# A vision-tower kernel on 8 cores: the identity by a transfer of its own, the embedding bias added in PSUM, the positions as loaded

## The chip, the cores and the metric

One Trainium2 chip. The kernel runs on all 8 cores, each on 2 of the 16 images, with no traffic between cores. The metric is the device time of the slowest core in microseconds (us); a program that starts all cores is timed a few times and the median is given.

## The reference, cut to what matters

For each image x (128 x 512, cut into 1024 patches of 8 x 8 = 64 numbers):

```
h  = patches @ W.T + b + pos_embed                      # (1024, 64)
n  = layernorm(h)
k  = headnorm(n) * k_w + k_b ;  v = headnorm(n) * v_w + v_b      # 8 heads of 8 numbers
kv = sum over tokens of k x v / 1024                    # 8x8 for each head
h2 = h + (n @ kv per head + n)
x3 = layernorm(h2)
moe = top-2 of 16 experts, softmax weights, relu(x3 @ w1 + b1) @ w2 + b2
out = h2 + layernorm(x3 + moe) * gamma + beta
```

`headnorm` subtracts a head's mean and divides by its standard deviation (7 in the denominator) plus 1e-5.

## The kernel before, in words

Everything is float32 and is written out by hand for each engine: SP and ScalarE issue the loads, and TensorE, VectorE (DVE), ScalarE (ACT) and GpSimd (POOL) each run one list of instructions in order, with semaphores between them. k is the image of a core (0 or 1). Tokens lie on 128 partitions, 8 blocks of 64 channels along the row; two blocks are a pair of 128 columns.

The start, which the change touches. SP issues `tok_w` (weights, with the bias repeated on all rows), `pos`, `xin[1]`, a bias row for k and v, `w2`, `w1`, and after a wait for a memset `b2` and `centre`. ScalarE issues `xin[0]` and `per_row`, waits until `xin[0]` has landed, and then issues `fixed` and `vectors`. `fixed_sb` holds the identity (`eye`), the mask for `am`, `eyes_n`, the experts' numbers and a row of e. TensorE runs dummy matmuls of a block of ones (`keep_busy`, 128 x 128, in a bank that nobody reads), then the embedding: `embed(k)` has 2 halves, each of 2 matmuls of 176 columns (48 columns of head sums and centred head sums, 128 of the embedding) into a bank of its own. More dummies follow, and then `turn_tokens(0)`, the four transposes of the centred tokens `hcen[0]` with `eye`; it waits for `fixed_in`. Then dummies, `gram(0)` (tokens times tokens), `times_v`, `times_k` (which uses `eyes_n` and `eye`), and the attention matrix `am`, which VectorE masks out of `keys_bank` with `mask_n`.

POOL adds the bias to the positions in two halves (`add_bias_to_positions`, into `posb`), and VectorE adds `posb` to the embedding in PSUM (`add_position`, writes `h`), subtracts head means (`center_heads`, `hc`), sums squares and so on to `naug` (`normalise_heads`), then does the same for image 1; `scale_means` writes `hmc`. POOL's `center_tokens(k)` makes `hcen[k]` of `hc` and `hmc`. VectorE's list is fixed: its work for image 1 stands in front of `attention_matrix(0)`. ScalarE squares, takes roots, and scales `eye` by the norms' weights (`kv_diagonals`).

Behind `am` come, on the path to the expert layer: attention, statistics, `xn`, `turn_x`, gate logits, the choice of experts, and 64 hidden tiles (L1078) with 32 chunks of output products (L1093) in an order that interleaves both images.

fp32 matmuls appear in the profile as two instructions each.

Of the kernel before, what the change touches and what calls it, by code (L numbers as in the profile page):

```python
# [8 lines left out]
ALU = mybir.AluOpType  # L9
ACT = mybir.ActivationFunctionType  # L10
AX_X = mybir.AxisListType.X

P = 128
# [40 lines left out]

EYE, MASK, EYES, EXPERT, EULER = 0, P, 2 * P, 3 * P, 3 * P + NE
FIXED = EULER + T
# [22 lines left out]

def tower(nc, patches, tok_w, pos, vectors, kv_bias, per_row, w1, w2, b2, fixed, centre, out):  # L80
    with ExitStack() as ctx:
        def sb(name, shape, dt=F32):
            return ctx.enter_context(nc.sbuf_tensor(name, shape, dt))
# [5 lines left out]
        def sem(name):  # L89
# [3 lines left out]
        fixed_sb = sb("fixed_sb", [P, FIXED])  # L93
        eye = fixed_sb[:, EYE:EYE + P]
        mask_n = fixed_sb[:, MASK:MASK + P]
# [15 lines left out]
        wsum, whm, tokb = embed_w[:, SUMS:CENTRED], embed_w[:, CENTRED:EMBED], embed_w[:, BIAS:BIAS + C]  # L111
        pos_in_sb, posb = sb("pos_in_sb", [P, T * C]), sb("posb", [P, T * C])
        pos_sums, psum_h, ptsum, pos8 = (
# [52 lines left out]
            sem(x) for x in ("wt_in", "fixed_in", "vectors_in", "per_row_in", "pos_in", "w1_in", "w2_in", "b2_in"))  # L166
        k_bias_in, centre_in = sem("k_bias_in"), sem("centre_in")
        loaded = [sem(f"loaded{k}") for k in range(B)]
        stored = sem("stored")
        eps_ready, ones_ready, zero_ready = (sem(x) for x in ("eps_ready", "ones_ready", "zero_ready"))  # L170
        wsum_ready, wtsum_ready, whm_ready, posb_ready, pos_sums_ready, psum_ready, ptsum_ready, pos8_ready = (
            sem(x) for x in ("wsum_ready", "wtsum_ready", "whm_ready", "posb_ready", "pos_sums_ready", "psum_ready",
                             "ptsum_ready", "pos8_ready"))
# [116 lines left out]
        @block.sync  # L290
        def _(sp):
            sp.dma_start(embed_w[:, EMBED:], tok_w[:, :]).then_inc(wt_in, 16)
            sp.dma_start(pos_in_sb[:, :], pos[:, :]).then_inc(pos_in, 16)
            sp.dma_start(xin[1][:, :], patches[1, :, :]).then_inc(loaded[1], 16)
            sp.dma_start(kvaug[C:C + 1, :], kv_bias.unsqueeze(0)).then_inc(k_bias_in, 16)
            sp.dma_start(w2f[:, :], w2[:, :]).then_inc(w2_in, 16)
            sp.dma_start(w1f[:, :], w1[:, :]).then_inc(w1_in, 16)
            sp.wait_ge(zero_ready, 1)
            sp.dma_start(b2f[0:NE, :], b2[:, :]).then_inc(b2_in, 16)
            sp.dma_start(centre_sb[:, :], centre[:, :]).then_inc(centre_in, 16)  # L300
            sp.wait_ge(res_ready, 1)
            sp.dma_start(out[0, :, :], res[0][:, :]).then_inc(stored, 16)
            sp.wait_ge(end_res_pool, 1)
            sp.dma_start(out[B - 1, :, columns_of(0)], res[B - 1][:, columns_of(0)]).then_inc(stored, 16)
            sp.wait_ge(end_res_ready, len(PARTS) - 1)
            rest = slice(columns_of(1).start, W)
            sp.dma_start(out[B - 1, :, rest], res[B - 1][:, rest]).then_inc(stored, 16)
            sp.wait_ge(stored, 16 * (B + 1))

        @block.gpsimd  # L310
        def _(pool):
# [4 lines left out]
            nc.gpsimd.memset(b2f[:, :], 0.0).then_inc(zero_ready, 1)  # L316

            def add_bias_to_positions(half):
                pool.wait_ge(pos_in, 16)
                pool.wait_ge(wt_in, 16)  # L320
                nc.gpsimd.tensor_tensor(blocks(posb)[:, half * TT:(half + 1) * TT],  # L321
                                        blocks(pos_in_sb)[:, half * TT:(half + 1) * TT],
                                        tokb.unsqueeze(1).to_broadcast([P, TT, C]), ALU.add).then_inc(posb_ready, 1)

# [58 lines left out]

            add_bias_to_positions(0)
            add_bias_to_positions(1)
            center_tokens(0)
# [35 lines left out]
        def _(act):  # L422
            act.dma_start(xin[0][:, :], patches[0, :, :]).then_inc(loaded[0], 16)
            act.dma_start(per_row_sb[:, :], per_row[:, :]).then_inc(per_row_in, 16)
            act.wait_ge(loaded[0], 16)
            act.dma_start(fixed_sb[:, :], fixed[:, :]).then_inc(fixed_in, 16)
            act.dma_start(vectors_sb[:, :], vectors.unsqueeze(0).to_broadcast([P, VECTORS])).then_inc(vectors_in, 16)
            act.wait_ge(eps_ready, 1)
# [40 lines left out]
            def kv_diagonals():  # L469
                act.wait_ge(fixed_in, 16)  # L470
                for n in range(2):
# [108 lines left out]
        def _(dve):  # L580
# [13 lines left out]
            def sum_positions():  # L594

                dve.wait_ge(pos_in, 16)
                nc.vector.tensor_reduce(pos_sums[:, :], heads(pos_in_sb), AX_X, ALU.add).then_inc(pos_sums_ready, 1)
                dve.wait_ge(pos_sums_ready, 1)
# [12 lines left out]
            def add_position(k, half):  # L611
                dve.wait_ge(embedded, 2 * k + half + 1)
                dve.wait_ge(posb_ready, half + 1)
                nc.vector.tensor_tensor(pairs(h[k])[:, pairs_of(half)], embedding(k, half, EMBED, P),
                                        pairs(posb)[:, pairs_of(half)], ALU.add).then_inc(h_ready, 1)

# [206 lines left out]

            sum_embedding_weights()
            sum_positions()
            add_position(0, 0)
            sum_heads(0, 0)
# [127 lines left out]
        def _(pe):  # L955
            def keep_busy(bank, n):

                for _ in range(n):
                    nc.tensor.matmul(bank[:, 0:P], ones[:, :], ones[:, :], start=True, stop=True)  # L959

            def embed(k):

                pe.wait_ge(loaded[k], 16)
                pe.wait_ge(wt_in, 16)
                pe.wait_ge(whm_ready, 1)
                for half in range(2):
                    for i in range(HALF_PAIRS):
                        last = nc.tensor.matmul(embed_bank[k][half][:, i * PAIR:(i + 1) * PAIR],  # L968
                                                xin[k][:, pair_of(half * HALF_PAIRS + i)], embed_w[:, 0:PAIR],
                                                start=True, stop=True)  # L970
                    last.then_inc(embedded, 1)

            def turn_tokens(k):
                pe.wait_ge(fixed_in, 16)
                pe.wait_ge(hcen_ready, k + 1)
# [23 lines left out]
            def times_k(k):  # L999

                if k == 1:
                    pe.wait_ge(t_copied, 2)
# [138 lines left out]
            pe.wait_ge(ones_ready, 1)  # L1141
            keep_busy(hid[3], 6)
            embed(0)
            embed(1)
            keep_busy(hid[3], 3)
            turn_tokens(0)
# [5 lines left out]
            turn_tokens(1)  # L1152
            keep_busy(py, 15)
            turn_x(0, 0)
# [119 lines left out]
```

## Time and profile before

| | |
|---|---|
| median of 3 timed runs | 113.66 us (112.64 to 114.49) |
| the profiled execution | 112.2 us |
| its span, first to last instruction of the slowest core (core 2) | 110.4 us |
| spans of the eight cores | 108.0 to 110.4 us |
| PE busy | 97.4 us (88%) |
| DVE busy | 71.3 us (65%) |
| POOL busy | 51.9 us (47%) |
| ACT busy | 39.7 us (36%) |
| DMA | 3.47 MB, mean 31 GB/s |

Busy times are of core 2. Outside the span lie 1.8 us of start and end. The order of work is fixed, so the end moves with whichever chain of waits reaches it last, and the busy shares alone say little. Times in the rows below are microseconds from the span's start, unless marked ns.

### The profile page before, as it was taken

What the parts mean: (1) busy time and instruction counts of PE and PEld (TensorE: products, weight loads), DVE (VectorE), ACT (ScalarE), POOL (GpSimd) and SP (SyncE); (2) the same over time, 40 slices, a digit from 0 to 9 for tenths busy, and PEclk for the clock granted to TensorE, in tenths of its full rate; (3) what the DMA queues carried; (4) which work ended last, traced back from release to release, by engine and by line L of the source; (5) the groups of instructions that cost most, each with busy time, mean ns of one, the idle gap of its engine ahead of it and who ended that gap; (6) DMA issues with size and microseconds to landing.
All of it is one profiled execution on the core that took longest, in us unless ns stands there. A gap on an engine that the chain in (4) does not pass through costs nothing.

```text
span 110.4 us, 1645 instructions; the slowest of 8 cores (108.0 to 110.4 us)
## 1 busy us (share of the span) xinstructions
PE 97.4 (88%) x508; PEld 51.0 (46%) x508; DVE 71.3 (65%) x238; ACT 39.7 (36%) x99; POOL 51.9 (47%) x54
## 2 busy tenths in 40 slices
PE   6699088896898999999999999999999999989920
PEld 6589087895644533532335334333533233237810
DVE  0278950699789797999935988544727554345282
ACT  0064053221198520403595020640531862240380
POOL 2051237000060999999520293467814678922250
PEclk9999958999999999999999999999999999999998
DMA  1898600000000000000000000000000002000002
GB/s 30 228 313 284 168 7 0 6 0 0 0 0 0 0 0 0 0 0 9 0 3 0 0 0 0 3 6 0 0 0 0 0 0 95 0 0 6 0 0 98
DMA packets 1915, 3.47 MB, mean 31 GB/s; under 512 B 369, under 2 KB 1138, under 8 KB 1778
## 3 DMA queue, kind: packets, MB, share of 16 engines
q1 hardware_dynamic: 1330, 2.79, 8.7%
q10 hardware_dynamic: 576, 0.57, 1.7%
q8 instruction: 4, 0.07, 0.2%
q14 instruction: 5, 0.04, 0.1%
HBM read 2.84 MB, written 0.52 MB: 30 GB/s over the span
## 4 chain that ended last, share of the span: by engine, by line
PE 69%; DMA 12%; DVE 11%; ACT 2%; issue 2%; POOL 2%; DVEq 0%
PE hid L1078 26%; PE py L1093 15%; PE m L1093 11%; DMA fixed_sb<-in_fixed 9%; DMA xin<-in_patches 3%; PE m L1129 2%; PE m L1042 2%; PE py L959 2%; DVE xn L727 2%; POOL egap L363 2%; DVE h L698 1%; PE m L1054 1%; DVE halves L705 1%; PE py L989 1%; PE hid L980 1%
## 5 line engine op out<-in xcount | busy, mean ns | idle before, releaser
L801 DVE SCALAR_TENSOR_TENSOR hg<-hid,nb,gt 128x512 f32<-128x512 f32 x35 | 25.4, 745 | 19.3 <-PE hid L1078 9.1
L1078 PE MATMUL hid<-xs,w1f 64*128 64x512 f32 x128 | 34.6, 622 | 0.0
L381 POOL TENSOR_TENSOR hg<-rl,gt 128x512 f32<-128x512 f32 x21 | 27.3, 1315 | 14.5 <-ACT rl L499 11.2
L499 ACT ACTIVATE rl<-hid,per_row_sb 128x512 f32<-128x512 f32 x21 | 14.4, 687 | 28.6 <-PE hid L1078 28.3
L1078 PEld LDWEIGHTS hid<-xs,w1f 64*128 64x128 f32 x128 | 11.8, 185 | 18.2 <-issue 11.4
L1093 PE MATMUL py<-hg,w2f 128*64 128x512 f32 (+1 forms) x80 | 17.4, 560 | 0.0
L1093 PE MATMUL m<-hg,w2f 128*64 128x512 f32 (+1 forms) x80 | 13.9, 473 | 0.0
L363 POOL TENSOR_TENSOR egap<-fixed_sb,gap 128x8 f32<-128x8 f32 x2 | 3.3, 1652 | 18.7 <-DVE gap L745 18.7
L1093 PEld LDWEIGHTS py<-hg,w2f 128*64 128x64 f32 x80 | 5.0, 136 | 9.0 <-issue 6.4
L1093 PEld LDWEIGHTS m<-hg,w2f 128*64 128x64 f32 x80 | 4.7, 136 | 7.6 <-issue 7.2
L795 DVE SCALAR_TENSOR_TENSOR hg<-hg,nb,gt 128x512 f32<-128x512 f32 x5 | 6.8, 1401 | 0.0
L959 PE MATMUL py<-ones 128*128 128x128 f32 x46 | 6.7, 300 | 0.0
L959 PEld LDWEIGHTS py<-ones 128*128 128x128 f32 x46 | 6.3, 217 | 0.0
L381 POOL TENSOR_TENSOR hg<-hg,gt 128x512 f32<-128x512 f32 x3 | 4.2, 1423 | 3.7 <-ACT gt L492 3.7
L499 ACT ACTIVATE hg<-hid,per_row_sb 128x512 f32<-128x512 f32 x8 | 4.7, 704 | 2.3 <-PE hid L1078 2.3
L329 POOL TENSOR_TENSOR hcen<-hc,hmc 128x512 f32<-128x512 f32 x2 | 2.1, 1072 | 6.6 <-DVE hmc L644 6.6
L959 PE MATMUL hid<-ones 128*128 128x128 f32 x18 | 4.0, 401 | 1.0 <-POOL ones L312 1.0
L959 PEld LDWEIGHTS hid<-ones 128*128 128x128 f32 x18 | 3.8, 311 | 1.0 <-POOL ones L312 1.0
L980 PE MATMUL hid<-fixed_sb,hcen 128*128 128x128 f32 x4 | 1.1, 435 | 3.2 <-DMA fixed_sb<-in_fixed 3.2
L321 POOL TENSOR_TENSOR posb<-pos_in_sb,embed_w 128x256 f32<-128x256 f32 x2 | 1.5, 762 | 5.2 <-DMA pos_in_sb<-in_pos 5.2
L968 PE MATMUL hid<-embed_w,xin 128*128 128x176 f32 x8 | 2.7, 518 | 1.0 <-DVE embed_w L590 1.0
L492 ACT ACTIVATE gt<-m 128x512 f32<-128x512 f32 x3 | 1.7, 595 | 4.7 <-PE m L1054 4.7
(147 smaller groups left out, 122.6 us busy)
## 6 DMA issues: line engine op xcount, KB each, us to landing
w1f<-in_w SPq DMA_DIRECT2D x1, 1024.0 KB, 11.1
w2f<-in_w SPq DMA_DIRECT2D x1, 512.0 KB, 6.5
xin<-in_patches ACTq DMA_DIRECT2D x1, 256.0 KB, 3.4
pos_in_sb<-in_pos SPq DMA_DIRECT2D x1, 256.0 KB, 5.1
xin<-in_patches SPq DMA_DIRECT2D x1, 256.0 KB, 5.7
out<-res SPq DMA_DIRECT2D x1, 256.0 KB, 2.0
out<-res SPq DMA_DIRECT2D x2, 128.0 KB, 1.8
fixed_sb<-in_fixed ACTq DMA_DIRECT2D x1, 204.0 KB, 10.0
```

The source lines that it names most:

```text
L363: nc.gpsimd.tensor_tensor(egap[k][:, :], euler, gap[k][:, :], ALU.pow).then_inc(egap_ready, 1)
L381: nc.gpsimd.tensor_tensor(hg[g % HRING][:, :], relued(g)[:, :], gt[k][n][:, :], ALU.mult).then_inc(gated_pool, 1)
L499: nc.scalar.activation(relued(g)[:, :], hid[g % GROUP][:, :], ACT.Relu, bias=b1s[:, c:c + 1]).then_inc(relu_done, 1)
L727: last = nc.vector.tensor_scalar(xn[0][:, block_of(t)], h2[0][:, block_of(t)], stats2[0][:, t, 0:1], rstd2[0][:, t:t + 1], ALU.subtract, A ...
L795: nc.vector.scalar_tensor_tensor(hg[g][:, :], hg[g][:, :], nb1[:, c:c + 1], gt[k][n][:, :], ALU.add, ALU.mult).then_inc(gated_dve, 1)
L801: nc.vector.scalar_tensor_tensor(hg[g % HRING][:, :], hid[g % GROUP][:, :], nb1[:, c:c + 1], gt[k][n][:, :], ALU.max, ALU.mult).then_inc(g ...
L959: nc.tensor.matmul(bank[:, 0:P], ones[:, :], ones[:, :], start=True, stop=True)
L968: last = nc.tensor.matmul(embed_bank[k][half][:, i * PAIR:(i + 1) * PAIR], xin[k][:, pair_of(half * HALF_PAIRS + i)], embed_w[:, 0:PAIR], ...
L1042: last = nc.tensor.matmul(logit_bank[k][:, j * 2 * NE:(j + 1) * 2 * NE], xs[k][:, pair_of(j)], gate_w, start=True, stop=True)
L1078: nc.tensor.matmul(hid[(g + n) % GROUP][:, :], w1f[rows, pair_of(c)], xs[k][rows, :], start=True, stop=True).then_inc(s_done, 1)
L1093: last = nc.tensor.matmul(y[n * C:(n + 1) * C, 0:columns.stop - columns.start], w2f[:, block_of(c)], hg[(g + n) % HRING][:, columns], star ...
L1129: last = nc.tensor.matmul(m[0][:, pair_of(j)], yt[k][:, pair_of(j)], centre_sb[:, :], start=True, stop=True)
```

## The change

`eye` is taken out of `fixed` and loaded by a transfer of its own (`eye_in`, 64 KB) from ScalarE's queue, which now issues `xin[0]`, a row `tok_b` (352 numbers, the bias in the places of the embedding's columns, zeros elsewhere), `eye`, `per_row` and `fixed` with no wait between them. `vectors` goes to SP's queue, behind `w1`. Before the embedding's matmuls, TensorE writes the bias into each of the image's two banks with a one-row matmul (ones, 1 x 128, by `tok_b`, 1 x 352), and the embedding accumulates on top. VectorE adds the positions as loaded, so POOL's two additions go; the first addition stands ahead of the sums of positions in VectorE's list. What waited for `fixed_in` to use `eye` waits for `eye_loaded`; `times_k` waits for `fixed_in`. Dummies: 4 for 6, 6 for 3, 17 for 15.

```diff
-EYE, MASK, EYES, EXPERT, EULER = 0, P, 2 * P, 3 * P, 3 * P + NE
+MASK, EYES, EXPERT, EULER = 0, P, 2 * P, 2 * P + NE
...
-def tower(nc, patches, tok_w, pos, vectors, kv_bias, per_row, w1, w2, b2, fixed, centre, out):
+def tower(nc, patches, tok_w, tok_b, pos, vectors, kv_bias, per_row, w1, w2, b2, eye_in, fixed, centre, out):
...
         fixed_sb = sb("fixed_sb", [P, FIXED])
-        eye = fixed_sb[:, EYE:EYE + P]
+        eye_sb = sb("eye_sb", [P, P])
+        eye = eye_sb[:, :]
...
         wsum, whm, tokb = embed_w[:, SUMS:CENTRED], embed_w[:, CENTRED:EMBED], embed_w[:, BIAS:BIAS + C]
-        pos_in_sb, posb = sb("pos_in_sb", [P, T * C]), sb("posb", [P, T * C])
+        pos_sb, tok_b_sb = sb("pos_sb", [P, T * C]), sb("tok_b_sb", [1, HALF_PAIRS * PAIR])
...
             sem(x) for x in ("wt_in", "fixed_in", "vectors_in", "per_row_in", "pos_in", "w1_in", "w2_in", "b2_in"))
-        k_bias_in, centre_in = sem("k_bias_in"), sem("centre_in")
+        k_bias_in, centre_in, eye_loaded, tok_b_in = (
+            sem(x) for x in ("k_bias_in", "centre_in", "eye_loaded", "tok_b_in"))
...
         eps_ready, ones_ready, zero_ready = (sem(x) for x in ("eps_ready", "ones_ready", "zero_ready"))
-        wsum_ready, wtsum_ready, whm_ready, posb_ready, pos_sums_ready, psum_ready, ptsum_ready, pos8_ready = (
-            sem(x) for x in ("wsum_ready", "wtsum_ready", "whm_ready", "posb_ready", "pos_sums_ready", "psum_ready",
+        wsum_ready, wtsum_ready, whm_ready, pos_sums_ready, psum_ready, ptsum_ready, pos8_ready = (
+            sem(x) for x in ("wsum_ready", "wtsum_ready", "whm_ready", "pos_sums_ready", "psum_ready",
...
             sp.dma_start(embed_w[:, EMBED:], tok_w[:, :]).then_inc(wt_in, 16)
-            sp.dma_start(pos_in_sb[:, :], pos[:, :]).then_inc(pos_in, 16)
+            sp.dma_start(pos_sb[:, :], pos[:, :]).then_inc(pos_in, 16)
...
             sp.dma_start(w1f[:, :], w1[:, :]).then_inc(w1_in, 16)
+            sp.dma_start(vectors_sb[:, :], vectors.unsqueeze(0).to_broadcast([P, VECTORS])).then_inc(vectors_in, 16)
...
-            def add_bias_to_positions(half):
-                pool.wait_ge(pos_in, 16)
-                pool.wait_ge(wt_in, 16)
-                nc.gpsimd.tensor_tensor(blocks(posb)[:, half * TT:(half + 1) * TT],
-                                        blocks(pos_in_sb)[:, half * TT:(half + 1) * TT],
-                                        tokb.unsqueeze(1).to_broadcast([P, TT, C]), ALU.add).then_inc(posb_ready, 1)
-
...
-            add_bias_to_positions(0)
-            add_bias_to_positions(1)
...
             act.dma_start(xin[0][:, :], patches[0, :, :]).then_inc(loaded[0], 16)
+            act.dma_start(tok_b_sb[:, :], tok_b.rearrange("(o j) w -> o (j w)", o=1)).then_inc(tok_b_in, 16)
+            act.dma_start(eye, eye_in[:, :]).then_inc(eye_loaded, 16)
             act.dma_start(per_row_sb[:, :], per_row[:, :]).then_inc(per_row_in, 16)
-            act.wait_ge(loaded[0], 16)
             act.dma_start(fixed_sb[:, :], fixed[:, :]).then_inc(fixed_in, 16)
-            act.dma_start(vectors_sb[:, :], vectors.unsqueeze(0).to_broadcast([P, VECTORS])).then_inc(vectors_in, 16)
...
             def kv_diagonals():
-                act.wait_ge(fixed_in, 16)
+                act.wait_ge(eye_loaded, 16)
...
                 dve.wait_ge(pos_in, 16)
-                nc.vector.tensor_reduce(pos_sums[:, :], heads(pos_in_sb), AX_X, ALU.add).then_inc(pos_sums_ready, 1)
+                nc.vector.tensor_reduce(pos_sums[:, :], heads(pos_sb), AX_X, ALU.add).then_inc(pos_sums_ready, 1)
...
                 dve.wait_ge(embedded, 2 * k + half + 1)
-                dve.wait_ge(posb_ready, half + 1)
+                dve.wait_ge(pos_in, 16)
                 nc.vector.tensor_tensor(pairs(h[k])[:, pairs_of(half)], embedding(k, half, EMBED, P),
-                                        pairs(posb)[:, pairs_of(half)], ALU.add).then_inc(h_ready, 1)
+                                        pairs(pos_sb)[:, pairs_of(half)], ALU.add).then_inc(h_ready, 1)
...
             sum_embedding_weights()
+            add_position(0, 0)
             sum_positions()
-            add_position(0, 0)
...
+            def embedding_bias(bank):
+                nc.tensor.matmul(bank[:, 0:HALF_PAIRS * PAIR], ones[0:1, :], tok_b_sb[:, :], start=True, stop=False,
+                                 skip_group_check=True)
+
...
-                pe.wait_ge(loaded[k], 16)
-                pe.wait_ge(wt_in, 16)
-                pe.wait_ge(whm_ready, 1)
                 for half in range(2):
+                    pe.wait_ge(tok_b_in, 16)
+                    embedding_bias(embed_bank[k][half])
+                for half in range(2):
+                    if half == 0:
+                        pe.wait_ge(loaded[k], 16)
+                        pe.wait_ge(wt_in, 16)
+                        pe.wait_ge(whm_ready, 1)
...
                                                 xin[k][:, pair_of(half * HALF_PAIRS + i)], embed_w[:, 0:PAIR],
-                                                start=True, stop=True)
+                                                start=False, stop=i == HALF_PAIRS - 1, skip_group_check=True)
...
             def turn_tokens(k):
-                pe.wait_ge(fixed_in, 16)
+                pe.wait_ge(eye_loaded, 16)
...
+                pe.wait_ge(fixed_in, 16)
...
             pe.wait_ge(ones_ready, 1)
-            keep_busy(hid[3], 6)
+            keep_busy(hid[3], 4)
...
             embed(1)
-            keep_busy(hid[3], 3)
+            keep_busy(hid[3], 6)
...
             turn_tokens(1)
-            keep_busy(py, 15)
+            keep_busy(py, 17)
...
+    bias_row = np.zeros((HALF_PAIRS, PAIR), np.float32)
+    bias_row[:, EMBED:EMBED + P] = np.tile(np.asarray(L0_tok_b), 2)
+
...
     fixed = np.zeros((P, FIXED), np.float32)
-    fixed[:, EYE:EYE + P] = np.eye(P)
...
         "tok_w": np.concatenate([tok_w, np.broadcast_to(np.asarray(L0_tok_b), (P, C))], axis=1),
+        "tok_b": bias_row,
...
         "b2": np.asarray(L0_ffn_b2),
+        "eye": np.eye(P, dtype=np.float32),
```

## Rows read from the trace of the kernel before

**Rows 1.** The page's chain that ended last, core 2, by line.
```profile
PE hid L1078 26%; PE py L1093 15%; PE m L1093 11%; DMA fixed_sb<-in_fixed 9%; DMA xin<-in_patches 3%; PE m L1129 2%; PE m L1042 2%; PE py L959 2%; DVE xn L727 2%; POOL egap L363 2%; DVE h L698 1%; PE m L1054 1%; DVE halves L705 1%; PE py L989 1%; PE hid L980 1%
```

**Rows 2.** The same chain in order of time: start, duration (us), what.
```profile
4.19 10.04 DMA fixed_sb<-in_fixed
...
14.27 1.12 PE hid L980 x4
...
17.09 1.12 PE py L989 x16
...
19.69 0.30 DVE am L688
```

**Rows 3.** Cores: span and mean granted TensorE clock.
```profile
core 1: 108.0 us, clock 0.978
core 2: 110.4 us, clock 0.980
...
core 6: 109.1 us, clock 0.996
```

**Rows 4.** Timeline of VectorE, `am`, core 1, then core 6 (start, duration).
```profile
17.27 0.29 DVE L688 TENSOR_TENSOR am<-hid,fixed_sb 128x128 f32<-128x128 f32 x1 [1.39 <-PE hid L1005]
...
18.38 0.29 DVE L688 TENSOR_TENSOR am<-hid,fixed_sb 128x128 f32<-128x128 f32 x1 [2.28 <-PE hid L1005]
```

**Rows 5.** Timeline of TensorE, core 1: first embedding and first transposes.
```profile
5.08 1.43 PE L968 MATMUL hid<-embed_w,xin 128*128 128x176 f32 x8 [1.15 <-DVE embed_w L590]
...
13.29 0.66 PE L980 MATMUL hid<-fixed_sb,hcen 128*128 128x128 f32 x4 [1.58 <-DMA fixed_sb<-in_fixed]
```

**Rows 6.** Timeline of TensorE, core 6: dummies and first transposes.
```profile
10.74 1.49 PE L959 MATMUL hid<-ones 128*128 128x128 f32 x6
14.40 0.66 PE L980 MATMUL hid<-fixed_sb,hcen 128*128 128x128 f32 x4 [2.17 <-DMA fixed_sb<-in_fixed]
```

**Rows 7.** Timeline of TensorE, core 2.
```profile
0.99 2.93 PE L959 MATMUL hid<-ones 128*128 128x128 f32 x12 [0.99 <-POOL ones L312]
4.90 2.69 PE L968 MATMUL hid<-embed_w,xin 128*128 128x176 f32 x8 [0.97 <-DVE embed_w L590]
...
9.93 1.10 PE L959 MATMUL hid<-ones 128*128 128x128 f32 x6
14.27 1.12 PE L980 MATMUL hid<-fixed_sb,hcen 128*128 128x128 f32 x4 [3.23 <-DMA fixed_sb<-in_fixed]
...
21.46 3.51 PE L959 MATMUL py<-ones 128*128 128x128 f32 x30
25.42 0.44 PE L1032 MATMUL hid<-fixed_sb,xn 128*128 128x128 f32 x2 [0.44 <-DVE xn L727]
```

**Rows 8.** Windows, core 2: busy by engine (instructions), granted clock, DMA share, GB/s.
```profile
14.00:15.00 1.00, 0.73 (x4) 0.74 (x5) 0.99 (x5) 0.75 (x3) 0.00 (x0) 0.50 0.01 4
```

**Rows 9.** DMA issues, core 2: KB each, us from issue to landing.
```profile
xin<-in_patches ACTq DMA_DIRECT2D x1, 256.0 KB, 3.4
pos_in_sb<-in_pos SPq DMA_DIRECT2D x1, 256.0 KB, 5.1
...
fixed_sb<-in_fixed ACTq DMA_DIRECT2D x1, 204.0 KB, 10.0
...
per_row_sb<-in_per_row ACTq DMA_DIRECT2D x1, 25.0 KB, 5.3
```

**Rows 10.** Timeline of POOL, core 2.
```profile
6.32 1.48 POOL L321 TENSOR_TENSOR posb<-pos_in_sb,embed_w 128x256 f32<-128x256 f32 x2 [5.18 <-DMA pos_in_sb<-in_pos]
10.61 1.07 POOL L329 TENSOR_TENSOR hcen<-hc,hmc 128x512 f32<-128x512 f32 x1 [2.81 <-DVE hmc L644]
```

**Rows 11.** Timeline of VectorE, core 2.
```profile
6.27 0.69 DVE L597 TENSOR_REDUCE pos_sums<-pos_in_sb 128x64 f32<-128x512 f32 x1 [1.52 <-DMA pos_in_sb<-in_pos]
...
7.15 0.42 DVE L614 TENSOR_TENSOR h<-hid,posb 128x256 f32<-128x256 f32 x1
...
15.19 0.19 DVE L644 TENSOR_SCALAR hmc<-hm 128x64 f32<-128x64 f32 x1
```

## The prediction

> **What bounds the kernel now.** First comes the chain of work that ended last. Summed by line [rows 1], over half of it is matmuls of the expert layer (L1078, L1093), work that the change leaves alone. Its one other large piece is a transfer: `fixed_sb`, 9% of the span. In order of time [rows 2] that transfer is issued at 4.19, lands at 14.23 and releases the four transposes of batch 0's tokens (L980); four dummies, the Gram products (L989, 17.09) and two small products follow, and the attention matrix `am` (L688) starts at 19.69. So the stretch to look at is the one before 19.7 us, and I need to know whether time saved there survives to the end.
>
> The other cores answer that. Three of them [rows 3, 4]: `am` starts at 17.27, 18.38 and 19.69 on cores 1, 6 and 2, and their spans are 108.0, 109.1 and 110.4. Each span less its `am` is 90.7. Whatever moves `am` moves the end by as much, over 2.4 us at least.
>
> Then, why core 2 is the late one. On cores 1 and 6 the transposes take 0.66 us and follow at 13.29 and 14.40 [rows 5, 6]; from there to `am` is 4.0 us on both. On core 2 the distance is 5.4 (14.27 to 19.69), because TensorE had run out of work at 11.03 [rows 7] and is granted 0.50 of its clock at 14, the 1.2 GHz level [rows 8]. So the late transfer costs twice: the wait, and 1.4 us of slow clock behind it.
>
> **The change, part by part.** Every sum is of the instant at which `am` starts, in the profiled execution.
>
> *Identity by its own early transfer.* The transposes, and ScalarE's diagonals, no longer wait for 204 KB that land 10.0 us after issue, but for 64 KB issued at about 1.6, third on ScalarE's queue (issues there are some 0.43 apart). The nearest rows [rows 9] are `xin` (256 KB, 3.4 us), and 25 KB of `per_row`, queued second, which needed 5.3 and so landed at 6.5. The identity takes that place and should be in by 6 to 8; bounds are 4.2 (when `xin` lands) and 9. Both are far ahead of its use. `per_row` is then behind it, at 7 to 9; the first squares of ScalarE stand behind it in order, and they wait for VectorE until 9.6 by the sum below, so this is hidden with half a microsecond to spare. `fixed_sb`, now 140 KB, is first wanted by the product with `eyes_n` (about 15.5) and the mask in `am`. It is issued near 2.6 instead of 4.19, so even its present 10 us land it at 12.6. `vectors` moves to SP's queue, ahead of `b2` and `centre`, whose issues slip by about 1 us; all three are wanted at 27 us or later. `pos` (landed at 6.27) now shares the DMA engines with the identity; I allow it 0 to 0.5 us, which the later `h` below covers.
>
> What is late next is POOL's `hcen(0)`, issued at 10.61 for 1.07 us, done at 11.68 on core 2 [rows 10]. With nothing else changed the transposes would start there, and `am` at 11.7 + 4.0 = 15.7.
>
> *Bias in PSUM.* Four one-row matmuls of 352 columns are added, two ahead of each embedding, both banks of a batch first. Their moving columns are as many as those of a half embedding (2 x 176). A batch's embedding lasts 2.69 us at the low clock [rows 7], some 2.45 without the drain of its last matmul; so a batch's two bias matmuls cost 2.45 us there, and about 1.2 at the high clock (core 1's first embedding took 1.43 against 2.69 [rows 5]). No row has a one-row matmul; from below the bound is nothing, as for matmuls hidden while `xin` is under way, from above 2.45. I take 2.45, since the six dummies ahead of them took 2.93 us, 0.49 each [rows 7], the low level, and four will raise the clock no sooner. The Trainium skill, page TensorE: Matmul & The Clock Gate, section Step-by-step of its Part 2, has the same view, that streaming costs the moving columns and the number of rows does not matter, which speaks against this edit: a bias row is no cheaper than a full product.
>
> They start when the bias row lands: second on ScalarE's queue, behind `xin`, which landed at 4.17 on core 2. The row needs one engine's share of that to be over, so I take 3.9, bounds 3.3 and 4.6. The Trainium skill, page DMA: Bandwidth & Descriptors, section Anatomy of one DMA, gives transfers of the GpSimd path some 2 us of fixed cost, whatever their size; issued at 1.17 and if that held here, the row would land at 3.2, and by it, as an estimate, the sum below would be 0.7 lower.
>
> First half of the embedding is then readable at 3.9 + 2.45 + 1.25 + 0.15 (drain) = 7.75.
>
> *Positions as loaded.* POOL loses two additions (1.48 us from 6.32 [rows 10]), which nothing else on it was waiting behind. VectorE loses nothing: the same instructions run in a new order, with `h` first [rows 11]. Before, the row began at 6.27, when `pos` landed, with the sums of positions. Now the first instruction waits for the embedding, and the sums stand behind it although their data is there. So VectorE's whole row moves from 6.27 to 7.75, 1.5 us later. From its start to the end of `hcen(0)` is 11.68 - 6.27 = 5.4, hence 13.15. The row's last piece for this stretch, `hmc(1)`, ends at 15.38 + 1.5 = 16.9, which is before `am` and so no bound.
>
> *Dummies.* After the embeddings stand six instead of three. TensorE's load from 3.9 on is 4 x 2.45 + 6 x 0.43 = 12.4 us at the low clock, to 16.3; where the clock rises halfway, as on core 2 within the dummies at 9.93 (1.10 us for three [rows 7]), it ends at 10.5 + 2.9 = 13.4, with an earlier rise from 11.7. So TensorE arrives about when `hcen(0)` does, with no gap like the 3.2 us one [rows 7], and the clock should stay up. The two more dummies ahead of the first `turn_x` cost 0.47 (15 of them take 3.51 [rows 7]); they ended at 24.97, that is `am` + 5.3, and now end at `am` + 5.75, while `xn` released the step at `am` + 5.7 (25.42). So they are hidden to within a tenth; without that cover they cost 0.5.
>
> *Sum.* Transposes at 13.2, `am` at 13.2 + 4.0 = 17.15 on core 2. Cores whose `xin` lands last (some 0.25 later) give 17.4, and the slowest core decides: span 17.4 + 90.7 = 108.1, against 110.4. That is 2.3 us off. The profiled execution took 112.2 with a span of 110.4, so 109.9. It was faster than all three timed runs, whose median is 113.66; I carry the difference over unchanged: 113.66 - 2.3 = 111.3 or 111.4, and I say 111.3.
>
> **Rivals.**
> A, *the bias is hidden.* The row lands near 3.3 and the clock comes up early, as on core 1 before its first embedding. Then VectorE starts near 6.4, transposes at 11.8 to 12.4, `am` at 15.8 to 16.4, limited too by `hmc(1)` at 15.5 to 16: 3.3 to 3.9 us off, 110.0. For it: core 1's 1.43 us. Against: that followed six dummies, and now there are four and a pause.
>
> B, *the slow clock stays.* TensorE finishes early, idles before `hcen(0)`, and the transposes meet the low level again: 13.2 + 5.4 = 18.6 on some core, or the clock rises only as late as on core 6 (three dummies still took 1.49 there from 10.74 [rows 6]), and TensorE reaches the transposes at 14.3, `am` at 18.3. Gain 1.1 to 1.4: 112.4. For it: with eight cores, one such core is enough. Against: a gap of at most 1.5 us, and cores 1 and 6 kept the high clock over gaps of 1.6 and 2.2 [rows 5, 6].
>
> C, *slower.* The bias and dummies in front of the transposes keep TensorE busy at the low clock all through: if one-row matmuls do not raise it, the queue runs until 16.3, and `am` is at 16.3 + 4.0 to 5.4 = 20.3 to 21.7, so 0.6 to 2.0 us slower, 114.9. It decides as soon as TensorE reaches the transposes after 15.7. Speaks for it that 4.9 of the 12.4 us are one-row work which no row shows; against, that the clock rose within a busy stretch on each of the three cores of these rows.
>
> D, *nothing changes*, because something behind `am` takes the time back. The three spans [rows 3] speak against it, below 17.3 us nothing does.
>
> **How the numbers follow.** The forecast has 0.5, A 0.15, B 0.2, C 0.1, D 0.05. The forecast's own range, 110.4 to 112.2, comes from the row's landing (3.3 to 4.6) and 0.5 for `pos`. Left out below is the better half of A with luck beyond it, above the worse half of C: 109.7 to 114.0. A measurement of this kernel tells about 2% from no change, 2.27 us, that is 111.39: half of the forecast's chance lies below it, and most of A with a little of B, 0.45 together. Same: the other half, the rest of B and D, 0.45. Slower by 2% (over 115.9) needs C at its worst; with what I can't see, 0.1 stands for it.
>
> **What would show it.** In the profile after: the identity landing before 9; first bias matmul at 3.7 to 4.4 and 0.6 us for each of its instructions; first `h` at about 7.75 and not 7.15; transposes at 13.2, 0.66 us long, granted clock 1.00 from 12 to 20; `am` at 17.2 to 17.4; span less `am` again 90.7. I am wrong if `h` begins before 7 (A), if a core shows 0.50 between 12 and 18 (B), if the transposes wait for TensorE's own queue (C), or if the 90.7 grows (D).

## The result, and the profile after

The changed kernel takes 114.37 us (median of 10 runs, 113.95 to 114.86); the kernel before, run beside it, 113.8 (10 runs, 111.85 to 114.94). The ratio is 1.0153 with an interval of 1.0101 to 1.0204: slower, by 1 to 2%. The ratio leaves disturbed runs out, several of them of the kernel before, so it is larger than the quotient of the two medians, 1.005. The forecast was 111.3, with a range that ended at 114.0, so it was wrong, in its sign and in its range. What came about is its rival C.

The profiled execution took 114.42 us with a span of 112.6, that is 2.2 more than the span before [rows 3]. Read in the order of the prediction, first the page's chain by engine and by line (core 3).

```profile
PE 78%; DVE 11%; DMA 3%; ACT 2%; issue 2%; POOL 2%; ACTq 0%; DVEq 0%
PE hid L1081 26%; PE py L1096 15%; PE m L1096 11%; DMA tok_b_sb<-in_tok_b 3%; PE hid L956 2%; PE m L970 2%; PE hid L970 2%; PE m L956 2%; PE hid L953 2%; PE m L1132 2%; PE m L1045 2%; DVE xn L721 1%; POOL egap L359 1%; DVE h L692 1%; PE m L1057 1%
```

`fixed_sb`, 9% of the chain before [rows 1], is gone. In its place stand the small bias row and five groups of TensorE: bias (L956) and embedding (L970) of both batches, and the dummies (L953). In order of time, the same chain (start, duration, what):

```profile
1.17 3.17 DMA tok_b_sb<-in_tok_b
4.38 2.71 PE hid L956 x4
7.09 2.65 PE hid L970 x8
9.74 2.64 PE m L956 x4
12.38 2.65 PE m L970 x8
15.03 2.56 PE hid L953 x12
17.59 0.85 PE hid L982 x4
```

There is no gap in it: from 4.38 to 17.59, 13.2 us, nothing but TensorE's own queue holds the transposes (L982). Before, they were released by a transfer at 14.23 [rows 2]. The timeline of TensorE on the same core says the same, and shows the sizes (the bracket is the idle time before a group and its releaser).

```profile
0.99 2.07 PE L953 MATMUL hid<-ones 128*128 128x128 f32 x8 [0.99 <-POOL ones L315]
4.38 2.71 PE L956 MATMUL hid<-tok_b_sb,ones 1*128 1x352 f32 x4 [1.32 <-DMA tok_b_sb<-in_tok_b]
7.03 2.71 PE L970 MATMUL hid<-embed_w,xin 128*128 128x176 f32 x8
9.67 2.71 PE L956 MATMUL m<-tok_b_sb,ones 1*128 1x352 f32 x4
12.31 2.72 PE L970 MATMUL m<-embed_w,xin 128*128 128x176 f32 x8
14.82 2.77 PE L953 MATMUL hid<-ones 128*128 128x128 f32 x12
17.38 1.06 PE L982 MATMUL hid<-eye_sb,hcen 128*128 128x128 f32 x4
```

An embedding of 2.7 us is one at 1.2 GHz; core 1 showed 1.43 for the same at 2.4 GHz [rows 5]. So the whole queue ran at the lower level on this core, and so did the dummies: 2.77 us for twelve records, which take 1.50 at the higher level (first experiment below). The second embedding takes 2.71 or 2.72 us on all eight cores. On cores 1, 4, 5 and 7 the clock rises within the dummies behind it (1.75 to 2.34 us), which have 128 rows again. The other engines of core 3 (VectorE, POOL, VectorE) were ready long before:

```profile
8.60 0.42 DVE L608 TENSOR_TENSOR h<-hid,pos_sb 128x256 f32<-128x256 f32 x1 [3.83 <-PE hid L970]
...
13.12 1.07 POOL L325 TENSOR_TENSOR hcen<-hc,hmc 128x512 f32<-128x512 f32 x1 [11.98 <-DVE hmc L638]
...
21.84 0.29 DVE L682 TENSOR_TENSOR am<-hid,fixed_sb 128x128 f32<-128x128 f32 x1 [3.96 <-PE hid L1008]
```

`hcen(0)` is done at 14.19, 3.2 us before the transposes begin. And `am`, at 19.69 before [rows 2], starts at 21.84, with the end following as it did. The cores' spans:

```profile
core 3: 112.6 us, clock 0.991
...
core 7: 110.3 us, clock 0.999
```

112.6 - 21.84 = 90.8; on core 7 `am` starts at 19.54, and 110.3 - 19.54 = 90.8. Before it was 90.7 on three cores. On core 6 alone it is 91.3; there the granted clock averages 0.66 from 30 to 35 us, and 1.00 on the other cores. So the account closes on core 3: the transposes are 3.1 us later (14.27 to 17.38), the way from them to `am` is 1.0 us shorter (5.4 to 4.5, as the clock rises around the end of the transposes here), together 2.2.

The transfers did what they were to do (KB, us from issue to landing):

```profile
eye_sb<-in_eye ACTq DMA_DIRECT2D x1, 64.0 KB, 5.8
per_row_sb<-in_per_row ACTq DMA_DIRECT2D x1, 25.0 KB, 6.4
```

Issued at 1.80, the identity is in at 7.6, some ten microseconds ahead of its use; `fixed_sb`, issued at 2.67, took 10.1 and was in at 12.8.

### The profile page after: what moved, and what is told of

It is laid out like the page before. It is cut to its first block, busy times and chain, and to the rows that moved or that the text cites. A ratio compares the mean times of both kernels' runs of the same rounds, so it can differ in the third digit from the quotient of the medians.

```text
span 112.6 us, 1672 instructions; the slowest of 8 cores (110.3 to 112.6 us)
## 1 busy us (share of the span) xinstructions
PE 102.9 (91%) x522; PEld 53.7 (48%) x522; DVE 71.4 (63%) x238; ACT 39.7 (35%) x99; POOL 50.4 (45%) x52
## 4 chain that ended last, share of the span: by engine, by line
PE 78%; DVE 11%; DMA 3%; ACT 2%; issue 2%; POOL 2%; ACTq 0%; DVEq 0%
PE hid L1081 26%; PE py L1096 15%; PE m L1096 11%; DMA tok_b_sb<-in_tok_b 3%; PE hid L956 2%; PE m L970 2%; PE hid L970 2%; PE m L956 2%; PE hid L953 2%; PE m L1132 2%; PE m L1045 2%; DVE xn L721 1%; POOL egap L359 1%; DVE h L692 1%; PE m L1057 1%
## 5 line engine op out<-in xcount | busy, mean ns | idle before, releaser
L493 ACT ACTIVATE rl<-hid,per_row_sb 128x512 f32<-128x512 f32 x21 | 14.4, 686 | 28.6 <-PE hid L1081 28.2
L1096 PE MATMUL py<-hg,w2f 128*64 128x512 f32 (+1 forms) x80 | 17.4, 560 | 0.0
L953 PE MATMUL py<-ones 128*128 128x128 f32 x50 | 6.4, 278 | 0.0
L953 PEld LDWEIGHTS py<-ones 128*128 128x128 f32 x50 | 6.1, 198 | 0.0
L953 PE MATMUL hid<-ones 128*128 128x128 f32 x20 | 4.8, 429 | 1.0 <-POOL ones L315 1.0
L953 PEld LDWEIGHTS hid<-ones 128*128 128x128 f32 x20 | 4.5, 331 | 1.0 <-POOL ones L315 1.0
L956 PE MATMUL hid<-tok_b_sb,ones 1*128 1x352 f32 x4 | 2.7, 829 | 1.3 <-DMA tok_b_sb<-in_tok_b 1.3
L608 DVE TENSOR_TENSOR h<-hid,pos_sb 128x256 f32<-128x256 f32 x2 | 0.8, 424 | 3.8 <-PE hid L970 3.8
L1132 PEld LDWEIGHTS m<-centre_sb,yt 128*128 128x128 f32 x16 | 1.9, 191 | 2.0 <-issue 2.0
## 6 DMA issues: line engine op xcount, KB each, us to landing
w1f<-in_w SPq DMA_DIRECT2D x1, 1024.0 KB, 10.5
fixed_sb<-in_fixed ACTq DMA_DIRECT2D x1, 140.0 KB, 10.1
```

The lines of the kernel that those rows point to most:

```text
L493: nc.scalar.activation(relued(g)[:, :], hid[g % GROUP][:, :], ACT.Relu, bias=b1s[:, c:c + 1]).then_inc(relu_done, 1)
L956: nc.tensor.matmul(bank[:, 0:HALF_PAIRS * PAIR], ones[0:1, :], tok_b_sb[:, :], start=True, stop=False, skip_group_check=True)
L1096: last = nc.tensor.matmul(y[n * C:(n + 1) * C, 0:columns.stop - columns.start], w2f[:, block_of(c)], hg[(g + n) % HRING][:, columns], star ...
L1132: last = nc.tensor.matmul(m[0][:, pair_of(j)], yt[k][:, pair_of(j)], centre_sb[:, :], start=True, stop=True)
```

## The experiments

The theory to test: TensorE's queue is what ends late, and it does so because its clock does not rise while every second group is one-row matmuls. Its rivals: that the queue is too long whatever the clock does (the dummies, above all); that the shorter lead of dummies and the pause behind them keep the clock low; that the moved transfers or VectorE's new order cost the time; and that it is the operands' data, not the rows. Each ratio below is to the kernel before, run beside it on the same chip, with its interval. Unless another is named, the core shown is the slowest.

### The bias taken out

```diff
 for half in range(2):
-    pe.wait_ge(tok_b_in, 16)
-    embedding_bias(embed_bank[k][half])
-for half in range(2):
...
-    start=False, stop=i == HALF_PAIRS - 1, skip_group_check=True)
+    start=True, stop=True)
...
+pe.wait_ge(tok_b_in, 16)      # in turn_tokens
```

The bias row is still loaded. The transposes now wait for it too, but it has long landed by then.

> The changed kernel without its four bias matmuls (the embedding bias is left out of the result). Theory 1: what made the changed kernel slow is TensorE's queue in front of the first transposes, 4 x 2.65 us of bias and embedding and six dummies, nearly all at the low clock, and its half made of one-row matmuls does not raise the clock. Without them the embedding starts at about 4.8, h at about 6.4, the transposes at 11.8 to 12.5, am at 15.8 to 16.6, span about 107 and a ratio of 0.965 to 0.975. Theory 2 (something else in the change, the transfers or the new order on VectorE, costs the time): am stays above 18 and the ratio above 0.99.

Measured: 110.03 us, ratio 0.9693 (0.9616 to 0.9769). TensorE on core 5:

```profile
5.42 2.69 PE L967 MATMUL hid<-embed_w,xin 128*128 128x176 f32 x8 [2.34 <-DVE embed_w L584]
7.90 2.27 PE L967 MATMUL m<-embed_w,xin 128*128 128x176 f32 x8
10.00 1.50 PE L953 MATMUL hid<-ones 128*128 128x128 f32 x12
12.70 0.63 PE L980 MATMUL hid<-eye_sb,hcen 128*128 128x128 f32 x4 [1.20 <-POOL hcen L325]
```

The clock rises inside the second embedding (2.27 us, then 1.50 for the dummies), and the transposes wait for POOL's `hcen`, no longer for TensorE. So the four matmuls cost 4.6 points of the ratio; the slowest span is 5.2 us shorter without them (107.4 against 112.6). That is nearly all of the 5.35 us that they last at the low level, though the 1.20 us of wait that appears here should have covered a part. The lead was four dummies and the pause behind them 2.34 us, longer than with the bias (1.32), and the clock still rose in the queue: neither is enough to keep it down. Nor do the transfers or VectorE's new order make the kernel slow, for both are in this one.

### The same columns, all 128 rows

Each bias matmul is replaced by one of 128 rows with the same 352 columns, in the same place and behind the same wait; it adds 1 instead of the bias. POOL fills the constant first, here and in the next experiment.

```diff
-nc.tensor.matmul(bank[:, 0:HALF_PAIRS * PAIR], ones[0:1, :], tok_b_sb[:, :], ...
+nc.tensor.matmul(bank[:, 0:HALF_PAIRS * PAIR], ones[:, :], rows_sb[:, :], ...   # rows_sb: 1/128
```

> The changed kernel with each bias matmul replaced by one of 128 rows and the same 352 columns (a constant 1/128 in all rows, which adds 1 instead of the bias). Same number of instructions and columns, same wait for the bias row. Theory 1 (one-row matmuls do not raise the clock): the clock rises between 7.5 and 11, the queue ends by 13.6 or so, transposes at 13.6 to 14.3 when hcen is there, am at 17.6 to 18.3, span 108.3 to 109, ratio 0.975 to 0.985. Theory 2 (the clock rises late whatever the rows, because only four dummies lead and there is a pause behind them): transposes at 16 to 17.4 and am at 20 to 21.8 as in the changed kernel, ratio 1.01 to 1.02.

Measured: 110.97 us, ratio 0.9785 (0.9706 to 0.9864). Core 5:

```profile
4.58 2.71 PE L958 MATMUL hid<-rows_sb,ones 128*128 128x352 f32 x4 [1.51 <-DMA tok_b_sb<-in_tok_b]
7.09 2.56 PE L973 MATMUL hid<-embed_w,xin 128*128 128x176 f32 x8
9.43 1.49 PE L958 MATMUL m<-rows_sb,ones 128*128 128x352 f32 x4
10.76 1.36 PE L973 MATMUL m<-embed_w,xin 128*128 128x176 f32 x8
11.95 1.50 PE L955 MATMUL hid<-ones 128*128 128x128 f32 x12
14.23 0.63 PE L985 MATMUL hid<-eye_sb,hcen 128*128 128x128 f32 x4 [0.78 <-POOL hcen L327]
```

This is the forecast's picture: the clock rises within the queue (on all eight cores it is up before the second embedding, 1.36 us), TensorE is done at 13.45 and waits 0.78 us for `hcen`; `am` starts at 17.17 to 18.18. The queue is not too long in columns. The first pair costs 2.71 us with 128 rows as it did with one.

### One row again, with the same constant

The kernel of the last experiment with one row of its operands; it adds 1/128 instead of the bias.

```diff
-ones[:, :], rows_sb[:, :]
+ones[0:1, :], rows_sb[0:1, :]
```

> The kernel of the 128-row run with one thing changed: the same constant 1/128, but only one row of it (ones 1 x 128 by constant 1 x 352), so the data is as regular as there and only the number of rows is that of the changed kernel. Theory 1 (the number of rows decides whether this work raises the clock): as the changed kernel, second embedding still 2.7 us, transposes at 16 to 17.4, am at 19.5 to 21.8, ratio 1.01 to 1.02. Rival (the data, or the extra memset, made the difference): as the 128-row run, am at 17.2 to 18.2, ratio 0.98.

Measured: 114.59 us, ratio 1.0127 (1.003 to 1.0225). Core 5 again, to stand beside the last fence:

```profile
9.27 2.71 PE L958 MATMUL m<-rows_sb,ones 1*128 1x352 f32 x4
11.91 2.72 PE L973 MATMUL m<-embed_w,xin 128*128 128x176 f32 x8
14.42 2.77 PE L955 MATMUL hid<-ones 128*128 128x128 f32 x12
16.98 0.70 PE L985 MATMUL hid<-eye_sb,hcen 128*128 128x128 f32 x4
```

Same operand values, places, columns and number of instructions, and the clock stays at 1.2 GHz through the second embedding on all eight cores; the transposes come 2.75 us later. Between this kernel and the last the rows are all that differs, and with them the value added, 1/128 for 1. It is also as slow as the change itself (1.0153), so the bias's own data plays no part.

### The six dummies behind the embeddings taken out

```diff
 embed(1)
-keep_busy(hid[3], 6)
 turn_tokens(0)
```

> The changed kernel without the six dummies between the embeddings and the first transposes. Theory 1: the queue ends 2.6 us sooner, at about 14.8; hcen is there at 14.2; transposes at about 15 on the core that had 17.4. If the clock is then still low they and the Gram products run at half speed: am at 19 to 20.4, span 109.7 to 111.1, ratio 0.99 to 1.00 to the kernel before. Theory 3 (the dummies only pay with what they cost, since they raise the clock): am at 21 or later, ratio 1.01 or more.

Measured: 112.8 us, ratio 0.9934 (0.9895 to 0.9972). Core 3:

```profile
12.59 2.72 PE L970 MATMUL m<-embed_w,xin 128*128 128x176 f32 x8
15.10 1.06 PE L982 MATMUL hid<-eye_sb,hcen 128*128 128x128 f32 x4
...
20.57 0.29 DVE L682 TENSOR_TENSOR am<-hid,fixed_sb 128x128 f32<-128x128 f32 x1 [2.40 <-PE hid L1008]
```

The transposes are 2.3 us earlier than in the change, but `am` only 1.3 (20.57 against 21.84; at most 20.4 was expected): 5.5 us lie between the two, as on core 2 before, since the clock is now low behind the transposes. So the dummies are a part of the loss, some 2 points of the ratio; even without them the kernel is 2 to 3 points behind what the transfers alone would give (below). They are what the longer queue makes harmful: in the run without the bias they stand in front of a wait of 1.20 us, which covers them.

### Eight leading dummies instead of four

```diff
-keep_busy(hid[3], 4)
+keep_busy(hid[3], 8)
```

> The changed kernel with eight leading dummies instead of four; they end at 4.4 to 4.8, when the bias row lands, so TensorE does not pause. Theory 1: on some cores, perhaps three of eight, the clock is up when the bias matmuls start, so that two of them take 1.35 instead of 2.7, with h at 6.5 to 7; it may fall again during the one-row work. On the others nothing changes, and the slowest core decides: ratio 1.00 to 1.02. Rival (the pause behind four dummies is what kept the clock low): all cores rise, transposes at 13 to 14, ratio 0.98.

Measured: 113.92 us, ratio 1.0106 (0.9999 to 1.0212), which doesn't settle it by time. The cores differ, and they tell more. Core 5, not the slowest:

```profile
0.99 3.72 PE L953 MATMUL hid<-ones 128*128 128x128 f32 x16 [0.99 <-POOL ones L315]
4.64 1.45 PE L956 MATMUL hid<-tok_b_sb,ones 1*128 1x352 f32 x4
6.02 1.46 PE L970 MATMUL hid<-embed_w,xin 128*128 128x176 f32 x8
7.41 2.24 PE L956 MATMUL m<-tok_b_sb,ones 1*128 1x352 f32 x4
9.57 2.72 PE L970 MATMUL m<-embed_w,xin 128*128 128x176 f32 x8
```

and windows of it (TensorE's busy time, then weight loads, VectorE, ScalarE, POOL; granted clock; DMA share; GB/s):

```profile
6.00:7.00 1.00, 1.00 (x7) 0.98 (x7) 0.08 (x1) 0.00 (x0) 0.00 (x0) 1.00 0.81 248
...
8.00:9.00 1.00, 1.00 (x3) 0.35 (x2) 0.90 (x5) 0.00 (x0) 0.00 (x0) 0.50 0.87 295
```

Here the clock is up when the first bias matmul starts (1.45 us) and falls to 0.50 during the second pair, 2.24 us, though TensorE is busy in every microsecond. It fell within the second pair on cores 0, 3 and 6 too (1.80 to 2.06 us); on 3 and 6 it had risen only within the first pair. On core 4 it stayed up, the transposes started at 12.60 and `am` at 16.55; on cores 1, 2 and 7 it did not rise before the dummies behind the embeddings, and `am` started at 20.9 to 21.2. So a longer lead decides on some cores whether the clock comes up ahead of the queue (with four dummies it does on none), but on most of these it does not keep it up. The slowest core sets the time, so a kernel that is fast on one core in eight gains nothing.

### The change's bias with the transfers as before

ScalarE's queue waits for `xin` again ahead of the identity and `fixed_sb`, `vectors` is back on it, `per_row` stands ahead of that wait, and the transposes and the diagonals wait for both.

```diff
+act.wait_ge(loaded[0], 16)
 act.dma_start(eye, eye_in[:, :]).then_inc(eye_loaded, 16)
 act.dma_start(fixed_sb[:, :], fixed[:, :]).then_inc(fixed_in, 16)
...
 pe.wait_ge(eye_loaded, 16)
+pe.wait_ge(fixed_in, 16)
```

> The changed kernel with the transfers put back: ScalarE waits for xin before it issues eye and fixed, vectors behind them, and the transposes and diagonals wait for both. The bias stays in PSUM. Theory 1: the late transfer (14.2) is now hidden behind TensorE's own queue, so am is where the changed kernel has it, 19.5 to 21.8, ratio 1.01 to 1.02; the early identity brought nothing as long as the bias matmuls are there. Rival (both costs add up): am at 22 or later, ratio 1.03 or more.

Measured: 114.68 us, ratio 1.0148 (1.008 to 1.0217), the change's own. Core 3, TensorE, with no wait in front of the transposes, and then the landings:

```profile
15.03 2.77 PE L955 MATMUL hid<-ones 128*128 128x128 f32 x12
17.59 0.88 PE L985 MATMUL hid<-eye_sb,hcen 128*128 128x128 f32 x4
```

```profile
fixed_sb<-in_fixed ACTq DMA_DIRECT2D x1, 140.0 KB, 9.8
eye_sb<-in_eye ACTq DMA_DIRECT2D x1, 64.0 KB, 9.8
```

The identity, issued at 4.60, is in at 14.4 instead of 7.6, `fixed_sb` at 14.8, and it makes no difference: under a queue that ends at 17.4 the early identity is worth nothing.

### The transfers of the change with the bias on POOL

POOL adds the bias to the positions again, VectorE's order and the number of dummies (6, 3 + 1, 15) are as before but for one dummy behind the embeddings; the identity, `per_row`, `fixed_sb` and `vectors` are transferred as in the change, without the bias row ahead of them.

```diff
-act.dma_start(tok_b_sb[:, :], ...).then_inc(tok_b_in, 16)
...
+add_bias_to_positions(0)
+add_bias_to_positions(1)
 center_tokens(0)
...
-keep_busy(hid[3], 4)
+keep_busy(hid[3], 6)
 embed(0)
 embed(1)
-keep_busy(hid[3], 6)
+keep_busy(hid[3], 4)
```

> The kernel before with the transfers of the changed one (identity by its own early transfer, fixed right behind, vectors on SP's queue, no wait for xin on ScalarE), but the bias added on POOL and VectorE's order as before; dummies 6, 4, 15. Theory 1: the transfers are the good half. h at 7.2 to 7.9 as before, hcen at 11.7 to 12.4, transposes there, am at 15.9 to 17.2, span 106.8 to 108, ratio 0.965 to 0.98. Theory 2 (the transfers bring nothing): am no earlier than 18.5, ratio 0.99 to 1.01.

Measured: 109.55 us, ratio 0.9681 (0.9588 to 0.9775), which beats both kernels: 3.2% faster than before, 4.2% than the change by the two medians. The slowest core, 1, TensorE and VectorE, and then its chain on the page:

```profile
5.42 2.69 PE L971 MATMUL hid<-embed_w,xin 128*128 128x176 f32 x8 [1.50 <-DVE embed_w L592]
...
12.18 0.63 PE L983 MATMUL hid<-eye_sb,hcen 128*128 128x128 f32 x4 [1.16 <-POOL hcen L332]
...
16.13 0.29 DVE L690 TENSOR_TENSOR am<-hid,fixed_sb 128x128 f32<-128x128 f32 x1 [0.41 <-PE hid L1009]
```

```profile
PE hid L1082 27%; PE py L1097 16%; PE m L1097 11%; DMA pos_sb<-in_pos 5%; PE m L1133 2%; PE m L1046 2%; POOL egap L366 2%; DVE xn L729 2%; DVE h L700 2%; PE m L1058 1%; DVE halves L707 1%; PE m L992 1%; PE m L1022 1%; POOL hcen L332 1%; ACT sq L522 1%
```

`am` at 16.13, and the span is 107.0, so again 90.9 between them. POOL's additions, which the change took away, cost nothing here: on none of the eight cores does VectorE's row up to `hcen(0)` wait for POOL, and the kernel is level with the one that leaves the bias out altogether (0.9681 and 0.9693). The chain now enters through `pos_sb`.

### No bias, and the sums of positions first

The kernel of the first experiment, bias left out, with VectorE's order of before.

```diff
-add_position(0, 0)
 sum_positions()
+add_position(0, 0)
```

> The run without bias matmuls (bias left out of the result), with VectorE's order as before: the sums of positions ahead of the first h. Theory: in the run without bias the first h started at 6.1 to 7.0 and the sums (0.9 us) behind it, although pos had landed at about the same time as the embedding's first half was done; ahead of it they fill part of that time, so hcen comes 0.3 to 0.9 earlier and am starts at 15.4 to 16.0 instead of 15.8 to 16.65; ratio 0.960 to 0.970. Rival (pos lands after the embedding, so the same instructions start at the same instant in either order): am as in the run without bias, within 0.1, ratio 0.969.

Measured: 109.93 us, ratio 0.9683 (0.9596 to 0.9771), which is the 0.9693 of the other order; `am` starts at 15.77 to 16.95 against 15.81 to 16.65. The gain in `am` that was expected (15.4 to 16.0) is there on one core only, as something else came in. On core 6 VectorE had its first `h` at 6.03, but on ScalarE, in front of the squares, stands this:

```profile
10.03 0.21 ACT L461 ACTIVATE nb<-per_row_sb 128x16 f32<-128x16 f32 x1 [5.43 <-DMA per_row_sb<-in_per_row]
```

`per_row` landed at 10.0, and the squares behind it waited. On five of the eight cores VectorE in turn waits for these squares (0.41 to 2.24 us), and on none in the first experiment; on the other three `pos` lands only at 6.7 to 7.0, about when the first half of the embedding is done. So what the order gains on VectorE is lost again. Core 6 is the slowest for one more reason: `xin[1]` landed at 8.1, and TensorE reached the transposes at 13.02 without a wait. No run has this order with an early `per_row`.

## Why the prediction was wrong

**The step that failed** is this one of the part on dummies: "where the clock rises halfway, as on core 2 within the dummies at 9.93 [...], it ends at 10.5 + 2.9 = 13.4". It took the rise seen in a queue of 128-row embeddings and dummies and carried it over to one in which every second group is one-row matmuls. With 128 rows in those four matmuls the clock rises by the point that the step names (second bias pair 1.49 us), and the kernel takes 110.97 us, 0.9785 of the kernel before, where the forecast's 111.3 was 0.979 of its 113.66. That these two agree so closely is partly luck: `am` came 0.8 later there than the sum had it, and the 1.5 us that the forecast carried over from the profiled execution to the median were 0.2 (110.75 and 110.97). With one row the clock doesn't rise ahead of the last dummies, on any core. The condition under which rival C was to decide, TensorE reaching the transposes after 15.7, was met on every core but the earliest (15.62 on core 7). C put `am` at 20.3 to 21.7 and the cost at 0.6 to 2.0 us; `am` came at 19.54 to 21.84 and the span grew by 2.2. Its chance of 0.1 was too small. What spoke against it, that the clock rose within a busy stretch on each of three cores, was evidence about other work, and the text said so of 4.9 of the 12.4 us. It is also weaker than it reads. On core 6 the six records of 1.49 us [rows 6] have the pace of the low level (twelve take 2.77 there in the change, 1.50 at the high level), so the rise came at their end or behind them. On core 1 the row shows a high clock behind a pause of 1.15 [rows 5]. Of the rows shown only core 2's 1.10 [rows 7] holds a rise in busy work.

**The terms one by one**, on core 3:
- Bias row in at 3.9 (3.3 to 4.6): the eight cores show 3.57 to 4.38. Right; half a microsecond late on core 3.
- 2.45 us per batch and bias, cold: right in kind. The steps of the chain are 2.64 to 2.71, so 0.2 more for each of four groups, 0.8 in all. With the row's 0.5 the cold end of the queue becomes 16.3 + 1.3 = 17.6, the measured 17.59.
- The Trainium skill, page TensorE: Matmul & The Clock Gate, section Step-by-step of its Part 2, was cited for a cost by columns and not rows. The runs agree: 2.71 us for a pair of either kind at the low level. It holds for the duration alone; that the rows change the clock is beside it.
- First `h` at 7.75: 8.60, by these same excesses. From there to the end of `hcen(0)` 5.4: 5.6. With 128 rows the transposes wait for this, at 14.23 on core 5 where 13.2 was forecast, and `am` starts at 18.18 instead of 17.4: so apart from the failed step the sum was 0.8 short. That is a second miss, small beside the first.
- Identity in by 6 to 8: 7.6. `fixed_sb` by 12.6: 12.8. That both are then off the path: right. That the saved wait reaches the end: only with the bias off TensorE (0.9681); under the bias it is worth nothing.
- `per_row` hidden by half a microsecond: in at 8.6 on core 3, and ScalarE's squares wait for VectorE until 10.67, so hidden here, by more than was said, since the bias made VectorE later. In the last experiment, without the bias matmuls and with the sums first, it is gone on five cores.
- Span less `am` 90.7: 90.8 on seven cores and 91.3 on core 6; up to 91.6 on single cores of the other kernels. Something behind `am` can add up to 0.9, but nothing took 2 us back, so rival D is out.
- Rival A (`h` before 7, 110.0) asked for a bias that is hidden. Only kernels with no bias on TensorE are there, 109.6 to 110.0.
- Rival B needs a gap before the transposes, or a queue that ends at 14.3. There is no gap, and the earliest core reached them at 15.62.

So of the 4.6 points of the ratio that the bias costs, 0.9 are its columns (0.9785 against 0.9693; the intervals overlap, but the fastest run of the one, 110.75, is slower than the slowest of the other, 110.22), and some 3.4 are the clock that one-row matmuls leave low (1.0127 against 0.9785, one row against 128 in otherwise the same kernel); the 0.3 that are left lie between the two one-row kernels, within the noise. Most of the latter lies ahead of `am` (21.49 against 18.18 on the slowest cores); about 0.6 us lies behind it, in a fall of the clock at 30 to 35 us like that of core 6 above, which the 128-row kernel has on no core.

**What stays open.** Which property of a one-row matmul the clock follows: rows of weights loaded, rows of moving data, or both, go together in every run here. Why, with eight leading dummies, core 4 kept the high clock while four cores lost it and three did not have it ahead of the last dummies isn't explained; nor is why the clock falls at 30 to 35 us on some cores only.

## What to carry to other kernels

A small matmul is no small thing on TensorE: count its columns, and ask whether its neighbours depend on the clock that comes before it, since one-row matmuls may keep the engine busy without raising that clock. Work on an engine with slack (1.48 us of POOL) is better left there than moved into the queue on the critical path. And when two edits meet at one wait, price each with the other in place: here the moved transfers are worth 3% with the bias on POOL and nothing with the bias on TensorE.

## What the runs showed of the hardware

Busy time, as the profile counts it, did not decide the granted clock in these runs; whether the matmuls had one row or 128 made the difference. Without a gap in the queue the second embedding took 2.71 or 2.72 us, the 1.2 GHz level, on all eight cores where every second group was one-row fp32 matmuls, and 1.36, the 2.4 GHz level, on all eight where those had 128 rows. And a clock already up fell from 1.00 to 0.50 shortly before 8 us in the run with eight leading dummies, with TensorE busy 1.00 of 1.00.

The Trainium skill, page TensorE: Matmul & The Clock Gate, section What's actually happening, says that the gate is set by how busy TensorE has recently been. The runs agree for 128-row matmuls (the rise inside the second embedding without the bias, 2.27 us); for one-row matmuls they differ if busy is read as the profile's busy time, and there the measurement decides.

One more thing for reading: on core 3 of the change the clock column of the windows shows full clock while the matmuls last as at 1.2 GHz.

```profile
10.00:12.00 2.00, 2.00 (x4) 0.83 (x3) 1.90 (x10) 0.42 (x2) 0.00 (x0) 1.00 0.99 296
```

In this stretch a pair of bias matmuls lasts 2.71 us against the 1.45 of the pair at the high clock above. The durations of a known shape are the surer sign of the level, and the mean clock of the page (0.991 for that core, 0.980 for core 2 before) says nothing of this stretch.
